# A decoder layer on one core: the row additions and projections are placed otherwise in the head-pair loop, and the cross-attention weights are turned in ten pieces of 128 columns

## The edit

The chunks of ScalarE's logarithms and exponentials go from five to six: blocks 2 and 3 become chunks of their own. VectorE adds block b+1 where it added block b, and GpSimd's addition of a block waits for VectorE's of the same block. The 24 projection steps of a pair stand in seven gaps (4, 4, 4, 3, 3, 3, 3) and not in six of 4. The logarithm and the exponential of the row sums are two calls, after chunks 1 and 3, and not one after chunk 2. In block 2 the 1232 weights of a token are turned as ten pieces of 128 columns (the last of 80), which cross the heads' borders; the values are laid out per piece in 25 head slots with zeros where a row is not of that head, and the ten products accumulate in one PSUM bank. The context is loaded three times side by side, late in block 1, and its values are built in the last pair.

```diff
-LOGS = ((0, 1), (1, 2), (2, 4), (4, 6), (6, 8))
+LOGS = ((0, 1), (1, 2), (2, 3), (3, 4), (4, 6), (6, 8))
+QK_STEPS = (0, 0, 4, 8, 12, 15, 18, 21, 24)
...
+XK = XH * KC
+XCH = -(-XK // P)
+XROWS = tuple(min(P, XK - P * j) for j in range(XCH))
+
+
+HEAD0 = tuple(P * j // KC for j in range(XCH))
+HEADS = tuple((P * j + XROWS[j] - 1) // KC - HEAD0[j] + 1 for j in range(XCH))
+XSLOT = tuple(sum(HEADS[:j]) for j in range(XCH + 1))
...
+    for j in range(XCH):
+        for i in range(HEADS[j]):
+            c[:XROWS[j], C_VM + XSLOT[j] + i] = (P * j + np.arange(XROWS[j])) // KC == HEAD0[j] + i
...
-        raw_qk = sb("raw_qk", [P, DC, 2, P])
-        raw_vg = sb("raw_vg", [P, DC, 2, P])
+        raw = sb("raw", [P, 2, DC * 2 * P])
+        raw_qk, raw_vg = (raw[:, k].rearrange("p (c h n) -> p c h n", c=DC, h=2) for k in range(2))
...
-        v_x = sb("v_x", [KC, B, XH, XD + 1])
+        v_blk = raw[:, :, 0:XSLOT[-1] * (XD + 1)].rearrange("p b (s d) -> p b s d", d=XD + 1)
...
-        p_t = vg[0:KC].rearrange("p a t -> p (a t)").rearrange("p (h t) -> p h t", t=P)
+        v_flat = raw[:, :, 0:XSLOT[-1] * (XD + 1)]
+        lg_flat = v_aug[:].rearrange("p a b t -> p (a b t)")[:, 0:XK]
+        p_t = vg[:].rearrange("p a t -> p (a t)")[:, 0:XCH * P].rearrange("p (j t) -> p j t", t=P)
...
+            sp.wait_ge(S_.split_ok, PAIRS)
+            sp.wait_ge(S_.sqk_ok, PAIRS)
+            for c in range(DC):
+                for r in range(3):
+                    sp.dma_start(ctx3[:, c, :, r * KC:(r + 1) * KC],
+                                 ctx_t[c * P:(c + 1) * P].rearrange("p (b k) -> p b k", b=B)).then_inc(S_.ctx_in, 16)
+            store_pair(PAIRS - 2)
...
+                pe.wait_ge(S_.g_ok, PAIRS)
...
                 for b in range(B):
-                    for cc in range(DC):
-                        mm = pe.matmul(ps_s[0:KC, 0, HALF + b * D:HALF + (b + 1) * D], ctx_sb[:, cc, b * KC:(b + 1) * KC],
-                                       w_x_sb[:, 2, cc, :], start=cc == 0, stop=cc == DC - 1)
+                    for j in range(XCH):
+                        k0, rows = P * j % KC, XROWS[j]
+                        h0, h1 = HEAD0[j], HEAD0[j] + HEADS[j]
+                        out = ps_s[0:rows, 1, b * HALF + XSLOT[j] * XD:b * HALF + XSLOT[j + 1] * XD]
+                        for cc in range(DC):
+                            mm = pe.matmul(out, ctx3[:, cc, b, k0:k0 + rows], w_x_sb[:, 2, cc, h0 * XD:h1 * XD],
+                                           start=cc == 0, stop=cc == DC - 1)
                 mm.then_inc(S_.kv_mm, 1)
...
                     values(p, b)
-                    if ahead == 2 and b >= 2:
-                        project_qk(p + 2, 4 * (b - 2), 4 * (b - 1), None if first else p)
+                    if ahead == 2:
+                        project_qk(p + 2, QK_STEPS[b], QK_STEPS[b + 1], None if first else p)
                     if ahead >= 1:
...
-            def turn_p(i, k, n):
-                if k == 0:
+            def turn_p(i, g, n):
+                if g == 0:
                     pe.wait_ge(S_.exp_ok, i + 1)
                     if n == 0:
                         pe.wait_ge(S_.rln_ok, PAIRS)
-                if n >= 1 or k >= 2:
-                    pe.wait_ge((S_.pta_ok, S_.ptd_ok)[k % 2], 2 * i + k // 2)
-                for j in range(HPB):
-                    mm = pe.transpose(ps_p[0:KC, (k % 2) * HALF + j * P:(k % 2) * HALF + (j + 1) * P], lg[:, HPB * k + j, :], ident)
+                if n >= 1 or g == 2:
+                    pe.wait_ge((S_.pta_ok, S_.ptd_ok, S_.pta_ok)[g], (2 * i, i, 2 * i + 1)[g])
+                for j in range(4 * g, min(4 * g + 4, XCH)):
+                    at = (g % 2) * HALF + (j % 4) * P
+                    mm = pe.transpose(ps_p[0:XROWS[j], at:at + P], lg_flat[:, P * j:P * j + XROWS[j]], ident)
                 mm.then_inc(S_.pt_mm, 1)
 
-            def x_values(i, h0, h1, n):
-                if h0 == 0:
-                    if n >= 1:
-                        pe.wait_ge(S_.x2_ok, i)
-                for h in range(h0, h1):
-                    if h % HPB == 0:
-                        k = h // HPB
-                        pe.wait_ge((S_.pta_ok, S_.ptd_ok)[k % 2], 2 * i + k // 2 + 1)
-                    mm = pe.matmul(bank_x[:, h * (XD + 1):(h + 1) * (XD + 1)], p_t[:, h, :],
-                                   v_x[:, bass.ds((i >> 3) & 1, 1), h, :], start=True, stop=True)
-                if h1 == XH:
+            def x_values(i, e0, e1, n):
+                if e0 == 0 and n >= 1:
+                    pe.wait_ge(S_.x2_ok, i)
+                for j in range(e0, e1):
+                    if j == 0:
+                        pe.wait_ge(S_.pta_ok, 2 * i + 1)
+                    if j == 4:
+                        pe.wait_ge(S_.ptd_ok, i + 1)
+                    if j == 8:
+                        pe.wait_ge(S_.pta_ok, 2 * i + 2)
+                    w = XD + 1
+                    mm = pe.matmul(bank_x[:, HEAD0[j] * w:(HEAD0[j] + HEADS[j]) * w], p_t[0:XROWS[j], j, :],
+                                   v_flat[0:XROWS[j], bass.ds((i >> 3) & 1, 1), XSLOT[j] * w:XSLOT[j + 1] * w],
+                                   start=j == 0, stop=j == XCH - 1, skip_group_check=True)
+                if e1 == XCH:
                     mm.then_inc(S_.avx_mm, 1)
...
-                woven(0, 0, 2)
+                woven(0, 0, 1)
                 if s3:
                     turn_p(t - 2, 2, n - 2)
-                    turn_p(t - 2, 3, n - 2)
-                woven(1, 2, 4)
+                woven(1, 1, 3)
                 if s2:
                     query(t - 1)
-                woven(2, 4, 6)
+                woven(2, 3, 5)
                 if s2:
                     logits(t - 1, n - 1)
-                woven(3, 6, 8)
-                woven(4, 8, 10)
-                woven(5, 10, 13)
-                woven(6, 13, 16)
+                woven(3, 5, 6)
+                woven(4, 6, 8)
+                woven(5, 8, 9)
+                woven(6, 9, 10)
...
+                dve.wait_ge(S_.wqk_ok, 2 * PAIRS)
+                dve.wait_ge(S_.wvg_ok, 2 * PAIRS)
                 for b in range(B):
-                    vv = dve.tensor_tensor(v_x[:, b, :, 0:XD], ps_s[0:KC, 0, HALF + b * D:HALF + (b + 1) * D].rearrange("p (h d) -> p h d", d=XD),
-                                           brow[0:KC, 1].rearrange("p (h d) -> p h d", d=XD), ALU.add)
+                    for j in range(XCH):
+                        rows, h0, h1 = XROWS[j], HEAD0[j], HEAD0[j] + HEADS[j]
+                        src = ps_s[0:rows, 1, b * HALF + XSLOT[j] * XD:b * HALF + XSLOT[j + 1] * XD]
+                        vv = dve.tensor_tensor(v_blk[0:rows, b, XSLOT[j]:XSLOT[j + 1], 0:XD], src.rearrange("p (h d) -> p h d", d=XD),
+                                               brow[0:rows, 1, h0 * XD:h1 * XD].rearrange("p (h d) -> p h d", d=XD), ALU.add)
+                vv.then_inc(S_.k_ok, 1)
+                dve.wait_ge(S_.k_ok, 2)
+                member = cst[:, C_VM:C_VM + XSLOT[-1]].unsqueeze(2)
+                for b in range(B):
+                    for j in range(XCH):
+                        rows, at = XROWS[j], slice(XSLOT[j], XSLOT[j + 1])
+                        dve.tensor_copy(v_blk[0:rows, b, at, XD:XD + 1], member[0:rows, at])
+                        vv = dve.tensor_tensor(v_blk[0:rows, b, at, 0:XD], v_blk[0:rows, b, at, 0:XD],
+                                               member[0:rows, at].broadcast_to([rows, HEADS[j], XD]), ALU.mult)
                 vv.then_inc(S_.kv_ok, 1)
...
                 for b in range(SB):
-                    if b == 6 and not first:
+                    if b == 3 and ahead == 2:
+                        copy_q(p + 2)
+                    if b == 5 and not first:
                         gate(p - 1)
-                    if b == 4 and ahead == 2:
-                        copy_q(p + 2)
                     if b == 7 and ahead == 2:
                         copy_k(p + 2)
-                    if b >= 2:
-                        add_second(p, b)
+                    if 1 <= b < SB - 1:
+                        add_second(p, b + 1)
                     if ahead >= 1:
                         guard(p + 1, b, NA * p + (b - 1) if b >= 2 else None)
...
-            def probs_t(i, k, n):
-                dve.wait_ge(S_.pt_mm, 4 * i + k + 1)
+            def probs_t(i, n):
+                dve.wait_ge(S_.pt_mm, 3 * i + 2)
                 if n >= 1:
                     dve.wait_ge(S_.avx_mm, i)
-                dve.tensor_copy(p_t[:, HPB * k:HPB * (k + 1), :].rearrange("p h t -> p (h t)"),
-                                ps_p[0:KC, HALF:2 * HALF]).then_inc(S_.ptd_ok, 1)
+                dve.tensor_copy(p_t[:, 4:8, :].rearrange("p j t -> p (j t)"), ps_p[:, HALF:2 * HALF]).then_inc(S_.ptd_ok, 1)
...
-                    probs_t(t - 2, 1, n - 2)
+                    probs_t(t - 2, n - 2)
                 if s4:
                     norm_x2(t - 3, n - 3)
                 if s2:
```

(50 more changed lines are left out.)

## What the kernel has to compute

```python
# block 1: 16 heads of 64, weights from distances
P = layernorm(x) @ W_in + b_in                   # Q, K, V, G for each head
W = (1e-4 + sqrt(max(q2 + k2 - 2 * Q @ K.T, 0))) ** -2
W = W / (1e-4 + W.sum(-1, keepdims=True))
x = x + (G * (W @ V)) @ W_out + b_out
# block 2: cross-attention on a context of 77 tokens, 16 heads of 16, masked
q, k, v = heads(layernorm(x) @ Wq.T + bq), heads(ctx @ Wk.T + bk), heads(ctx @ Wv.T + bv)
x = x + (softmax(q @ k.T / 4 + mask * -1e9) @ v) @ Wo.T + bo
# block 3: eight experts of width 704, two for each token
x = x + moe(rmsnorm(layernorm(x)), 8 experts, top 2)   # silu(y @ W1) * (y @ W2) @ W3
```

## The kernel as it stood

| | before |
|---|---|
| median of 3 runs | 1582.1 us |
| profiled execution, its own time | 1582.67 us |
| span of the profiled execution | 1580.8 us |
| TensorE matmul busy | 1420.2 us (90%) |
| VectorE busy | 1045.0 us (66%) |
| ScalarE busy | 927.3 us (59%) |
| GpSimd busy | 648.9 us (41%) |
| 60 us of the pair loop (560 to 620): PE, DVE, ACT, POOL busy | 57.56, 52.59, 55.45, 34.99 us |
| 80 us of the tile loop (1100 to 1180): PE, DVE, ACT, POOL busy | 72.42, 53.42, 21.71, 18.45 us |

### One profiled run, no edit

One profiled execution on the slowest core, in us unless ns is written; L12 is line 12 of the kernel. 1 busy time (PEld: TensorE's weight loads), 2 busy tenths in 40 slices (PEclk: granted clock), 3 DMA queues, 4 the chain that ended last, 5 costly groups with the idle time before them and its releaser, 6 DMA issues. The chain is left out here.

```text
span 1580.8 us, 23151 instructions
## 1 busy us (share of the span) xinstructions
PE 1420.2 (90%) x7425; PEld 902.6 (57%) x7426; DVE 1045.0 (66%) x1406; ACT 927.3 (59%) x646; POOL 648.9 (41%) x484
## 2 busy tenths in 40 slices
PE   6899999999999999999998569999984799999995
PEld 4555555555555555554554157777764566676664
DVE  7878998889888988898887726666665322222221
ACT  1879888988998899889989602222221122222221
POOL 5255456545554555455543512212220233333331
PEclk9899999999999999999999879999995899999998
DMA  4000000000000000000000313111120134233312
GB/s 145 14 1 15 27 27 13 13 27 27 13 13 27 27 13 13 27 27 13 7 14 14 113 40 109 44 42 53 46 81 14 22 87 139 35 82 81 88 30 70
DMA packets 67483, 66.90 MB, mean 42 GB/s; under 512 B 5152, under 2 KB 59936, under 8 KB 67424
## 3 DMA queue, kind: packets, MB, share of 16 engines
q1 hardware_dynamic: 60160, 56.58, 11.0%
q0 software_dynamic: 7296, 9.97, 3.8%
HBM read 48.70 MB, written 19.92 MB: 43 GB/s over the span
## 5 line engine op out<-in xcount | busy, mean ns | idle before, releaser
L1630 POOL TENSOR_TENSOR v_aug<-v_aug,wts 128x1024 f32<-128x1024 f32 x96 | 254.8, 2654 | 250.1 <-ACT wts L1483 245.5
L998 DVE TENSOR_SCALAR wts<-ps_s,k 128x1024 f32<-128x1024 f32 x240 | 297.2, 1280 | 85.4 <-PE ps_s L538 64.5
L1475 ACT ACTIVATE wts<-wts 128x4096 f32<-128x4096 f32 (+1 forms) x80 | 231.8, 2935 | 88.5 <-DVE wts L998 68.8
L553 PE MATMUL ps_o<-wts,g_r 128*64 128x512 f32 x1024 | 251.4, 614 | 11.3 <-ACT wts L1483 11.2
L1481 ACT ACTIVATE wts<-wts,eps_d 128x4096 f32<-128x4096 f32 (+1 forms) x80 | 241.5, 3019 | 0.2
L1483 ACT ACTIVATE wts<-wts 128x4096 f32<-128x4096 f32 (+1 forms) x80 | 235.1, 2939 | 2.5
L1396 DVE TENSOR_TENSOR wts<-rinv,ps_s 128x352 f32<-128x352 f32 x76 | 39.6, 521 | 253.7 <-ACT rinv L1548 170.6
L793 PE MATMUL ps_s<-wts,qk 128*128 x608 | 197.9, 469 | 3.1 <-issue 2.3
L987 DVE TENSOR_TENSOR v_aug<-v_aug,wts 128x1024 f32<-128x1024 f32 x96 | 156.1, 1626 | 5.4 <-ACT wts L1483 5.1
L538 PE MATMUL ps_s<-q_hi,k_hi 64*128 64x512 f32 x512 | 115.8, 446 | 40.3 <-DVE wts L998 30.1
L793 PEld LDWEIGHTS ps_s<-wts,qk 128*128 128x128 f32 x608 | 110.6, 192 | 64.6 <-issue 16.8
(11 more groups left out here) (240 smaller groups left out, 2425.2 us busy)
## 6 DMA issues: line engine op xcount, KB each, us to landing
wts<-in_w SPq DMA_DIRECT2D x16, 704.0 KB, 5.4
h_t<-o_raw SPq DMA_DIRECT2D x16, 512.0 KB, 2.6
qk<-h_t SPq DMA_DIRECT2D x16, 512.0 KB, 4.1
wts<-in_w SPq DMA_DIRECT2D x8, 640.0 KB, 7.1
raw_qk<-in_w_in SPq DMA_DIRECT2D x32, 128.0 KB, 2.2
raw_vg<-in_w_in SPq DMA_DIRECT2D x32, 128.0 KB, 2.2
acc<-wts SPq DMA_DIRECT2D x17, 128.0 KB, 1.7
wts<-in_x SPq DMA_DIRECT2D x2, 1024.0 KB, 6.0
```

What stands on the lines that cost most here:

```text
L553: mm = pe.matmul(ps_o[r, t], v_pair[:, b, r], wts[:, h, b, t], start=b == 0, stop=b == SB - 1)
L998: dve.tensor_scalar(wts[:, h, b, :], ps_s[:, h, :], k2[:, 2 * b + h:2 * b + h + 1], 0.0, ALU.add, ALU.max).then_inc(S_.max_ok, 1)
L1475: act.activation(chunk(start, end), chunk(start, end), ACT.Sqrt).then_inc(S_.sqrt_ok, 1)
L1630: pool.tensor_tensor(acc_w[:, 0], acc_w[:, 0], wts[:, 0, b], ALU.add).then_inc(S_.add_ok, 1)
```

## A guess before measuring

TensorE was taken to set the pair loop's time, with gaps waiting for VectorE, and a VectorE-TensorE chain to bound block 2. The terms -15 - 16 + 2 = -29 us gave 1553 us, range 1534 to 1572 us.

## On the chip

The kernel now needs 2.4% less time.

The changed kernel takes 1543.66 us (median of 4 runs, 1542.54 to 1546.54) where the kernel before took 1583.03 us beside it (1578.71 to 1584.6). The ratio is 0.9758, with a 95% interval of 0.9734 to 0.9782. The profiled execution has a span of 1540.7 us against 1580.8 us.

A forecast was written before the change was run, and what follows sets the result against it.

The forecast's parts named there:

- TensorE waits for VectorE's emptying of the distance bank: Pair loop: TensorE's gaps total 30.1 us, about 2.0 us a pair; 0.57 us of wait followed the slow addition.
- Half of those waits: Pair loop: filled gap, sooner additions and GpSimd kept off save 1.0 us a pair, 15 us in all.
- The 0.5 us more of ScalarE in a pair: Pair loop: two added pairs of instructions cost ScalarE some 0.5 us a pair, mostly off the path.
- VectorE might wait for weights a block sooner and delay its guards: Pair loop, strongest counter-case: 3 us a pair, 45 us in all, giving 1598 us; chance of slower 0.04.
- Block 2 would gain 1.0 us a tile: Block 2: fewer products and turns and one VectorE copy less save 1.0 us a tile, 16 us over 16 tiles.
- The reason given for the part that doesn't count: Block 2: VectorE's masking and maximum must precede its division, and the norms behind stay as long; 1.0 us a tile counts.
- The longer context stage would be hidden by ScalarE's slack but for 2 us: Last pair: 20 small two-step products and some 50 more VectorE operations, mostly hidden by ScalarE's slack; 2 us lost.

The follow-up runs named there:

- the pair-loop part alone: Kernel before plus sooner additions, GpSimd behind VectorE, seven gaps and six chunks; block 2 and its context as before: 1556.73 us, ratio 0.9841.
- block 2's part alone: Kernel before plus ten pieces, their block values and the late context; pair loop as before, with five chunks and six gaps: 1586.11 us, ratio 1.0026.

## Afterwards

### Why the prediction was right in its time and wrong in its terms

The main cause of the 39 us is the pair loop, where 14 pairs take 50.7 us in place of 53.0 us, 31 us together. There TensorE hardly waits for VectorE any more: its idle time in these pairs fell from 38.3 to 10.1 us. Three waits of a pair went. One of 0.91 us stood in the gap without a projection. One of 0.57 us stood behind the addition that ran into GpSimd's and took 3.45 us. One of 0.64 us was for VectorE's small copy that a pair's first distances need; it was 8.9 to 9.5 us of the run in the three kernels with the additions in their old place and GpSimd free, and 0.7 to 1.2 us in all four with the additions a block sooner. With the pair-loop part alone the kernel took 1556.7 us against 1580.9 us. With the whole change less GpSimd's wait for VectorE it took 1628.1 us, and with the whole change less the block sooner 1716.2 us, so the two belong together; with only the seventh gap taken back it took 1552.9 us. Splitting ScalarE's logarithms and exponentials into six chunks in place of five is part of all of these kernels, and what it does by itself was not measured.

The prediction gave 1553 us, 29 us down from 1582.1 us; measured were 1543.7 us, 39 us down from the 1583.0 us of the runs beside it. Its terms, one by one:

- TensorE waits for VectorE's emptying of the distance bank, and the addition that took 3.45 us beside GpSimd's is one reason: right, though the wait behind it was only 0.57 of the 2.45 us of TensorE's idle time in a pair. TensorE's idle time ahead of the distance products fell from 40.3 to 11.7 us and VectorE's 96 additions from 156.1 to 124.9 us.
- Half of those waits, 1.0 us a pair, would go, 15 us in all: mis-sized. It was 2.3 us a pair and 31 us. The base was too small, as it counted only the 30.1 us put down to the guards out of 40.3 us of idle time, and left out 8.9 us of waits for VectorE's small copy ahead of a pair's first distances, of which 0.8 us were left; and of the 40.3 us seven tenths went, not half. Taking the seventh gap back cost 0.65 us a pair, so about 1.6 us are those of the additions with their chunks. The 0.5 us more of ScalarE in a pair was 0.2 us (48.53 to 48.69 us busy) and stayed hidden.
- VectorE might wait for weights a block sooner and delay its guards: it did not happen. Its additions waited 2.8 us in the whole run.
- Block 2 would gain 1.0 us a tile, 16 us: the mechanism was right, and so was the size in the steady tiles, 11.7 us over 12 of the 15 steps from one reciprocal to the next (the third to the fourteenth). In all it was 20.6 us between the first and the last reciprocal, as the last step took 8.3 us where it was 14.3 us: there nothing else covers the head products, and they took 7.0 us for 16 at a granted clock of 0.50, and 2.5 us for ten at 0.76. The reason given for the part that doesn't count holds in kind: TensorE's work in a tile fell by 2.3 us (15.19 to 12.89 us), and 1.1 us of it turned into waits for ScalarE's exponentials and VectorE's copy.
- The longer context stage would be hidden by ScalarE's slack but for 2 us: this step failed. The row sums of the last pair came 53.3 us after its start instead of 42.3 us. The 40 value products took 11.8 us on TensorE ahead of that pair's own values, where four took 1.9 us, and VectorE's additions, queued behind the context's small operations, began 29.3 us into the pair in place of 18.4 us; ScalarE had finished at 35.2 us and GpSimd had been idle for 36.4 us. With the pair-loop part alone the row sums came at 43.2 us, so the context costs 10.1 us there and the order of the additions 0.9 us. About 3 of the 11.8 us (an estimate from the rates of these products at 0.98 and 0.50) are the clock, which stood at 0.50 for the last 6.3 us of the products. What was overlooked is that the slack of the slowest engine is of no use to work queued in front of what that engine's results need.

So the sum came near in part by luck: a loop gain 16 us too small and a tile gain 5 us too small stood against a context cost some 8 us too small.

That an addition takes 3.4 us rather than 1.2 us when GpSimd's is under way, and GpSimd's 3.4 us rather than 2.4 us when VectorE's is, is what the traces show for two operations that read and write SBUF on both sides. The guard, which reads PSUM, took its usual 2.48 us for two beside GpSimd. The Trainium skill, page "SBUF — State Buffer", section "SBUF: two separate sides", calls the port pair of the two engines "an exclusive lock, not a bandwidth split", which goes to whoever starts first, and lists VectorE's operations with two SBUF inputs, when GpSimd's reads SBUF, among those that need it; the traces agree, as the late engine's operation is longer by nearly the remainder of the other's (VectorE's by 2.22 us where 2.36 us of GpSimd's were left).

For the ten pieces, a weight load of 77 rows took 192 ns before and one of 128 rows takes 193 ns now, while the loads of the turns went from 147 ns with 77 columns to 165 ns with 128. The Trainium skill, page "TensorE: Matmul & The Clock Gate", section "Step-by-step: what each phase is for", says that the load's time scales with the columns and that the number of rows does not matter. The traces agree on the rows; with the columns the time rose too, but by 12% for 66% more columns. So full rows were nearly free.

### What to carry to other kernels

Where VectorE and GpSimd both work on SBUF and one of them feeds TensorE, look in the timeline for operations of one kind with two durations (here 1.2 and 3.4 us), and let the less urgent engine wait for the other; do it only where its own result is needed a whole step later, or the wait moves onto the path. Test such a loop as a whole: with the additions sooner but GpSimd not held back the kernel took 1628.1 us, with GpSimd held back but the additions not sooner 1716.2 us, with neither 1607.7 us, with both 1543.7 us. Where waits of TensorE grow, compare its busy time for the same matmuls as well as its idle time: filling the gap without the new additions lengthened the loop by 21.8 us, of which 19.6 us were the lower granted clock. Setup work put into a pipeline's drain is not hidden by the slack of the busiest engine; ask which queue it stands in and what is behind it.

### What the runs showed that was not expected

- The same pair loop took 53.0 us in one kernel and 54.1 us in another, steadily over 12 pairs, because an addition started 0.07 us ahead of GpSimd's in the one and 0.04 us behind it in the other. An unrelated change can so cost 13 us in the loop: block 2's part alone measured 1586.1 us against 1580.9 us, though it is worth 13 us on the ordered loop.
- A small VectorE copy is held too. In the last pair of the kernel with block 2's part alone, three of the 20 copies of 2 or 3 columns lasted 2.33 to 2.35 us beside GpSimd's additions, where the others took 0.15 to 0.17 us, and VectorE's additions began only 40.6 us into the pair.
- A wait of 2 us of TensorE inside the loop can be followed by a stretch at a granted clock of 0.55, in which a distance block takes 3.6 us and not 2.1 us; another wait of 2.11 us was not. The loop of the changed kernel and that of the one before ran at 1.00. With GpSimd not held back the loop's mean was 0.96, and 26 of its 86 us more were the same matmuls taking longer.
